# Two lags of a software-pipelined slot-attention kernel: the MLP half's low product at two steps, the attention half's LayerNorm apply at five

### What does this kernel compute?

```python
x_in = ln(ctx); k = x_in @ wk + bk; v = x_in @ wv + bv
slots = q_mu + exp(q_logsig) * ln(x)
for _ in range(3):
    prev = slots
    q = ln(slots) @ wq + bq                                        # lnq
    attn = softmax(k @ q^T / scale, over slots) + 1e-8
    attn = attn / sum(attn, over rows)
    slots = (attn^T @ v) @ wu + bu + prev
    h = ln(slots) @ w1 + b1                                        # lnm
    slots = gelu(h) @ w2 + b2 + slots
    slots = ln(slots + cond)                                       # lnp
x = x + slots
x = x + layernorm(gelu(ln(x) @ tern(W_fc)^T)) @ tern(W_proj)^T     # lnf
```

### What was edited?

MLP items have their low product, its sum, statistics and coefficients at lag 2 instead of 3, and their apply at 3 instead of 4; attention items keep their low product at 3 and have their apply at 5 instead of 4. `staged` gives the items that a step has at such a pair of lags: at step 10 of a round there are two low products (attention item 7 and MLP item 0), at step 18 none. The following stages shift by a step with it: `Y` (or `X`) at 4 instead of 5 (3 instead of 4 in the last round), the `S` shift at 5 instead of 4, lnq's statistics and apply three and two steps before the transposes instead of two and one, lnf one step earlier, and the feed-forward part at step 16 instead of 17.

```diff
+LOW, APPLY = (3, 2), (5, 3)
+Q_STATS, Q_APPLY = 3, 2
...
-        FFN_STEP = STEPS + 1
+        FFN_STEP = STEPS
...
+        def staged(t, s, lags, last):
+            found = [item(t, s, lag, last) for lag in lags]
+            return [it for half, it in enumerate(found) if it and it[1] == half]
# POOL: coefficients, Y or X, lnq's coefficients, the shift of S
-                if it := item(t, s, 3, last):
+                for r, half, b in staged(t, s, LOW, last):
                     ln_coef(pool, lnp if half else lnm, r * B + b, b, shift=not half)
...
-                if it := item(t, s, 4 if last else 5, last):
+                if it := item(t, s, 3 if last else 4, last):
...
-                if it := item(t, s, -2, last):
+                if it := item(t, s, -Q_STATS, last):
...
-                if it := item(t, s, 4, last):
+                if it := item(t, s, 5, last):
# ACT: the applies, lnq's apply
-                if it := item(t, s, 4, last):
-                    r, half, b = it
+                for r, half, b in staged(t, s, APPLY, last):
...
-                if it := item(t, s, -1, last):
+                if it := item(t, s, -Q_APPLY, last):
# DVE: what follows the low product, lnf
-                if s in (STEPS - 3, STEPS - 1):
+                if s in (STEPS - 4, STEPS - 2):
...
-                it3 = item(t, s, 3, last)
-                fill = it3 and it3[1] == 0
+                tail = staged(t, s, LOW, last)
+                fill = tail and tail[0][1] == 0
...
-                if it := item(t, s, 3, last):
-                    r, half, b = it
+                for at, (r, half, b) in enumerate(tail):
...
+                    fold = chunk is not None and at == 0
# PE: the low product
-                if it := item(t, s, 3, last):
-                    r, half, b = it
+                for r, half, b in staged(t, s, LOW, last):
```

More of the change, by code:

```diff
@@ L460, in rounds @@
                 if last:
-                    if s in (STEPS - 2, STEPS):
-                        k = (s - STEPS + 2) // 2
+                    if s in (STEPS - 3, STEPS - 1):
+                        k = (s - STEPS + 3) // 2
                         ln_coef(pool, lnf, k, k, shift=False)
                     norm_coefs(t, s, last)
-                if it := item(t, s, 4 if last else 5, last):
+                if it := item(t, s, 3 if last else 4, last):
                     r, half, b = it
@@ L477, in rounds @@
                                     .then_inc(y_ready, 1)
-                if it := item(t, s, -2, last):
+                if it := item(t, s, -Q_STATS, last):
                     r, half, b = it
-                    if half == 0 and s + 2 >= STEPS:
+                    if half == 0 and s + Q_STATS >= STEPS:
                         ln_coef(pool, lnq, (r - 1) * B + b, b)
@@ L614, in rounds @@
                                    accum_out=absum[:, k:k + 1]).then_inc(mag_ready, 1)
-                if it := item(t, s, -1, last):
+                if it := item(t, s, -Q_APPLY, last):
                     r, half, b = it
-                    if half == 0 and s + 1 >= STEPS:
+                    if half == 0 and s + Q_APPLY >= STEPS:
                         ln_apply(act, lnq, (r - 1) * B + b, b, Y[:, b], XH[:, b], xq_ready)
@@ L826, in into_ffn @@
                         dve.tensor_copy(lnb_out[:, j], ps_low[0][:, 1, D:2 * D]).then_inc(lnb_copied, 1)
+                if s in (STEPS - 4, STEPS - 2):
+                    k = (s - STEPS + 4) // 2
+                    stats_f(k, k)
                 if s in (STEPS - 3, STEPS - 1):
                     k = (s - STEPS + 3) // 2
-                    stats_f(k, k)
-                if s in (STEPS - 2, STEPS):
-                    k = (s - STEPS + 2) // 2
                     apply_f(k, k)
@@ L839, in rounds @@
                 head = isinstance(t, int) and not last
-                at_q = item(t, s, -2, last)
-                at_q = at_q if at_q and at_q[1] == 0 and s + 2 >= STEPS else None
+                at_q = item(t, s, -Q_STATS, last)
+                at_q = at_q if at_q and at_q[1] == 0 and s + Q_STATS >= STEPS else None
                 def sum_q():
@@ L889, in rounds @@
                         sum_q()
-                        if chunk is not None:
+                        if fold:
                             ternary_below(t * B + k, cut)
```

### Where does the old version spend its time?

How to read it: one execution, slowest core, us unless ns; L and a number is a source line. 1 busy time by engine, 2 the same in 40 slices (tenths; PEclk the granted TensorE clock), 3 DMA queues, 4 the chain that set the end, 5 groups by cost and what they waited for, 6 DMA issues and landing times. The chain is left out here.

```text
span 344.5 us, 6938 instructions
## 1 busy us (share of the span) xinstructions
PE 318.0 (92%) x1758; PEld 260.1 (76%) x1758; DVE 290.9 (84%) x851; ACT 236.0 (69%) x563; POOL 200.4 (58%) x385
## 2 busy tenths in 40 slices
PE   8999999999999879998998979999887899999995
PEld 8887888888788757787887768787764476777774
DVE  2799968898589999696899998996898999999874
ACT  2368986956657768558478587665546888888881
POOL 3168965456657658555577576555552984544331
PEclk9999999999999999999999999999999899999999
DMA  8897000000000000000000000000000000000001
GB/s 287 308 334 326 0 1 2 0 0 3 1 2 1 0 3 2 2 1 0 0 0 1 0 0 1 2 0 2 1 0 0 3 30 34 30 2 28 33 30 61
DMA packets 5310, 13.19 MB, mean 38 GB/s; under 512 B 672, under 2 KB 672, under 8 KB 4896
## 3 DMA queue, kind: packets, MB, share of 16 engines
q1 hardware_dynamic: 4160, 10.88, 8.6%
q10 hardware_dynamic: 1120, 1.98, 1.5%
HBM read 10.76 MB, written 2.10 MB: 37 GB/s over the span
## 5 line engine op out<-in xcount | busy, mean ns | idle before, releaser
L291 DVE BATCH_NORM_STATS2 stats<-S 128x6 f32<-128x256 f32 (+1 forms) x112 | 42.1, 417 | 9.4 <-DMA S<-ctx 3.5
L342 PE MATMUL ps_mid<-XT,wt 128*128 128x256 f32 x192 | 45.8, 382 | 3.4 <-ACT XT L353 3.4
L342 PE MATMUL ps_low<-V,PR 128*128 128x257 f32 x192 | 46.0, 382 | 1.4 <-DVE PR L861 1.4
L342 PE MATMUL ps_mid<-XT,KT 128*128 128x256 f32 x192 | 45.5, 380 | 0.3 <-ACT XT L353 0.3
L342 PE MATMUL ps_low<-wn,GT 128*128 128x256 f32 x192 | 45.2, 379 | 0.0
L342 PEld LDWEIGHTS ps_low<-V,PR 128*128 128x128 f32 x192 | 36.1, 190 | 7.6 <-DVE PR L861 1.8
L318 ACT ACTIVATE XH<-S,lnm_ab 128x256 f32<-128x256 f32 x48 | 26.2, 596 | 21.7 <-POOL lnm_ab L312 21.7
L342 PEld LDWEIGHTS ps_mid<-XT,wt 128*128 128x128 f32 x192 | 34.6, 190 | 8.0 <-ACT GT L637 2.9
L342 PEld LDWEIGHTS ps_low<-wn,GT 128*128 128x128 f32 x192 | 36.4, 190 | 4.9
L307 POOL TENSOR_TENSOR lnp_ab<-lnp_mv,mhalf 128x2 f32<-128x2 f32 x24 | 16.7, 695 | 37.9 <-DVE lnp_mv L299 37.9
L309 POOL TENSOR_TENSOR lnm_ab<-lnm_mv,mhalf 128x2 f32<-128x2 f32 x24 | 17.4, 723 | 36.7 <-DVE lnm_mv L299 36.7
(11 more groups left out here) (124 smaller groups left out, 700.7 us busy)
## 6 DMA issues: line engine op xcount, KB each, us to landing
S<-ctx SPq DMA_DIRECT2D x8, 256.0 KB, 4.2
X<-x SPq DMA_DIRECT2D x8, 256.0 KB, 3.6
out<-X SPq DMA_DIRECT2D x8, 256.0 KB, 2.0
rowv<-rows SPq DMA_DIRECT2D x1, 1920.0 KB, 10.5
wf<-w_fc_t SPq DMA_DIRECT2D x1, 1024.0 KB, 12.1
wf<-w_proj_t SPq DMA_DIRECT2D x1, 1024.0 KB, 14.4
wt<-w_tr ACTq DMA_DIRECT2D x1, 512.0 KB, 4.3
wn<-w_nat ACTq DMA_DIRECT2D x1, 512.0 KB, 5.5
```

The costliest lines, as they stand in the source:

```text
L291: dve.bn_stats(ln.st[:, at, j, 0:6], tiles[:, j]).then_inc(ln.stats_done, 1)
L342: last = pe.matmul(dst(m), lhs_t[:, c, m * P:(m + 1) * P], rhs[:, c, 0:n], start=(c == 0), stop=(c == 1))
```

### How long did it take before?

| | |
|---|---|
| median of 3 runs | 346.77 us |
| the profiled execution, its own time | 346.39 us |
| its span in the trace | 344.5 us |
| PE busy | 318.0 us (92%) |
| DVE busy | 290.9 us (84%) |
| ACT busy | 236.0 us (69%) |
| POOL busy | 200.4 us (58%) |

### Faster or slower?

The kernel now needs 1.4% less time.

The kernel after the change took 342.94 us, the median of 6 runs (340.61 to 343.71), beside 347.06 us before in the same comparison: a ratio of 0.9856, 95% interval 0.9829 to 0.9883, about 5 us less (the two medians are 4.1 us apart). The profiled execution took 340.61 us (span 338.7 us). Executions of one kernel differ by 2 us and more, in part with the mean granted TensorE clock (before: 345.85 to 347.95 us at 0.995 or more, 347.9 to 348.6 us at 0.989 or 0.99; after: 340.61 and 341.06 us at 0.995, 342.89 to 343.71 us at 0.989 or 0.99), so medians of few runs carry that too.

What follows compares the result with a forecast made beforehand. PE was taken to set the time in most rounds, with DVE crowded at round ends and feed-forward entry. Gains of 3.5 and 1.5 us less 1.5 us charged gave -3.5 us: 343.3 us, range 339.5 to 347.5.

Steps and rivals of the forecast that it cites:

- four terms: Across the kernel: round ends 3.5 us gained, feed-forward entry 1.5 us gained, Gelu wait 1.5 us charged, later attention apply almost nothing.
- PE is full there, so the later attention apply alone should bring almost nothing: Attention half: the later apply lifts ACT's 16.1 us of coefficient waits, but with PE full gains almost nothing alone.
- Round ends: Ends of rounds one and two: about half of PE's 7.3 us idle time is taken back, 3.5 us.
- the Gelu loop: Rounds one and two: low product at lag 2 needs its Gelu a step sooner, behind ACT's waiting apply; 1.5 us charged.
- The entry to the feed-forward part: Entry to the feed-forward part: about a quarter of PE's 5.87 us idle time is taken back, 1.5 us.
- The slower side: Rounds one and two: half of 16 MLP items stall PE 0.9 us, 7 us against 5 gained, 349 us; slower 0.20.

### Why was the prediction right in its time, and partly wrong in where it comes from?

The forecast was 343.3 us, 3.5 us less than 346.77; the kernel took 342.94 us, by the ratio of 0.9856 about 5 us less. The direction was right and the size near it, but two of the four terms were not.

The main cause of the measured gain: two kinds of wait of TensorE on ScalarE's queue went or shrank, one at the turn from attention to MLP, one at the end of a round. The rounds, from the first transposes of the first item to those of the last MLP half, went from 164.62 to 159.56 us. The later apply of the attention half is worth 3.0 to 3.2 us of that (161.63 us with it alone, 162.77 us with everything but it). The MLP tail at lag 2 and lnq's lead are worth 1.9 to 2.1 us together (162.77 us without the attention apply, and 159.56 beside 161.63 us with it).

The lengths of TensorE's steps, from one item's transposes to the next one's, say the same: with the moved low product counted at its 1.73 us, the steps around the two turns became 3.5 us shorter, and those around the two round ends 1.6 us. The tail and the lead can't be sized one by one. With the attention apply in place, the tail and the early feed-forward entry without the lead gave nothing (162.04 beside 161.63 us), and the lead then 2.5 us; without it, the tail gave 1.2 us (163.43 us, in a trace in which the clock fell for a moment) and the lead 0.7 us (162.77 us).

Point by point:

- **"PE is full there, so the later attention apply alone should bring almost nothing": the step that failed.** With that apply alone at five steps the kernel took 344.84 us beside 346.84 us (ratio 0.9935, 0.9905 to 0.9965). The premise came from the stretch from 232 to 248 us, which says nothing of this: it lies in the MLP half of the last round, holds at most 1.3 of the 16.1 us that ScalarE waited for these coefficients, and ScalarE does its applies behind the Gelu there. In rounds one and two they stand ahead of it, and at the turns TensorE was not full: it waited 0.96, 0.53 and 1.51 us for copies of `XT` that stood behind ScalarE's wait for coefficients (1.94 us before one apply) and, for two of the three, a table load of 1.28 us. The apply at five steps took these waits from 3.3 to 0.3 us, and the rounds became 2.99 us shorter. The 16.1 us that ScalarE waited was a bad measure of the price either way: 3 us of it reached TensorE.

- **Round ends, forecast as 3.5 us because a low product leaves the crowded queue of VectorE and lnq's apply gets a step of lead: right place and nearly right size, the reason only in part.** Less the 1.5 us charged for the Gelu loop, the forecast here was 2.0 us, and the tail and the lead together brought 1.9 to 2.1 us. The lighter queue by itself didn't show in the time: with the tail moved but lnq and the attention apply left where they were, the kernel took 346.19 us (ratio 0.9985, 0.9962 to 1.0007), its rounds 1.2 us shorter. With only lnq's lead taken out of the changed kernel, TensorE's wait for lnq's apply was back at 7.2 us, beside 7.5 us before and none after the change, and the rounds were 2.5 us longer. So the step between apply and transposes is what takes this wait away. It brings 2.5 us and not 7.5, since TensorE now meets the next waits: 1.41 us at each of two round ends for `XT`, behind ScalarE's table load and exponential, 0.43 us at each for `XT` behind VectorE, and 2.0 instead of 0.7 us in the rounds for the scaled attention weights.

- **The lead without the tail.** With lnq's apply two steps ahead but its statistics where they were, the kernel took 368.14 us: ScalarE waited 42.5 us in 16 waits for coefficients made in the same step. The apply could not move without its statistics; whether the two could move without the low product was not tried.

- **The loop through low product, VectorE, apply and Gelu, charged with 1.5 us: right.** TensorE's matmuls waited 1.1 us for Gelu in the rounds after the change, and not before. The two steps in question are 1.7 us longer than undisturbed ones. The slower side, a stall of 0.9 us at half of the 16 MLP items, didn't come: there were two such waits. With the attention apply undone there were two as well, of 2.2 us together, at the turns.

- **The entry to the feed-forward part, forecast as 1.5 us: not found at an equal clock.** VectorE did use the stretch that was free (11.04 us busy from 232 to 248 us before, 14.25 us in the same stretch of the work after, which begins 5.72 us earlier), yet from the last MLP half to the end it took 131.76 us, 131.84 before; the idle time moved to a wait of 2.75 us for the low parts of the first feed-forward item. With the entry at its old step the kernel took 343.06 us, 0.1 us more; its ratio to the kernel before, 0.9901 beside 0.9856, leaves room for more, but at an equal clock the executions agree.

So the forecast of 5 us in gains less 1.5 in costs came out near the truth in part by luck, through two errors of opposite sign: 1.5 us at the entry that did not show, and 3 us at the turn to the MLP half that it had written off. Only its 2.0 us for the round ends less the Gelu loop came as forecast.

### What carries over to other kernels?

In a software pipeline whose engines issue in order, a lag isn't only slack for its own item: an apply that waits for its coefficients holds whatever stands behind it in that queue, so price a wait by the copies behind it that the bottleneck needs. Look for the bottleneck's idle time in every kind of step, the turns between halves too, and not in a sample of the steady part. Here a lead counted only with producer and consumer in different steps: moving lnq's apply without its statistics cost 21 us, far more than the lead was worth.

### What did the runs show of the hardware?

At the entry to the feed-forward part the granted clock falls for a few microseconds, after stretches in which TensorE has been partly idle, and for how long differs between the kernels' traces. Windows of 2 us, of the kernel with the attention apply alone:

```profile
265.00:267.00 2.00, 0.66 (x4) 0.42 (x4) 2.00 (x3) 2.00 (x6) 2.00 (x3) 1.00 0.00 0
...
269.00:271.00 2.00, 2.00 (x10) 1.60 (x11) 1.76 (x7) 1.29 (x4) 2.00 (x2) 0.50 0.00 0
271.00:273.00 2.00, 2.00 (x12) 1.40 (x10) 0.93 (x1) 0.97 (x3) 1.92 (x4) 0.50 0.01 4
```

0.50 is the lower of the two levels, 1.2 GHz. With the tail and the entry alone the clock fell within the rounds too, after a wait of 2.70 us, and a mid product took 3.49 instead of 1.89 us. This goes with much of the difference between executions of one kernel, which is as large as a part of this change (with lnq's lead undone from 342.43 us at 0.995 to 346.77 us at 0.97). That is why the parts are sized here by the lengths of the rounds, at a clock of 1.00 but for that one kernel, and not by the medians. The Trainium skill, "TensorE: Matmul & The Clock Gate", section "What's actually happening", says that activity releases a throttle on the clock, which has two levels, half and full; the trace agrees, with 0.50 and 1.00.

VectorE's scaling of the attention weights takes about twice as long beside POOL's add into `Y`. From the timelines before the change, POOL's add and VectorE's scaling beside it, and the same scaling with no add beside it:

```profile
118.08 1.53 POOL L476 TENSOR_TENSOR Y<-XH,rowv 128x256 f32<-128x256 f32 x2
```

```profile
118.40 1.36 DVE L861 TENSOR_SCALAR PR<-PR,rinv 128x256 f32<-128x256 f32 x2
...
133.36 0.62 DVE L861 TENSOR_SCALAR PR<-PR,rinv 128x256 f32<-128x256 f32 x2
```

1.36 beside 0.62 us, and so in all four places where it meets that add before the change (1.36 or 1.37 us). The Trainium skill, "SBUF — State Buffer", section "SBUF: two separate sides", says that VectorE, in some of its operations, and GpSimd share one pair of ports as an exclusive lock, and the loser waits; these durations are in line with that, and no run here took the add away to show that it is the cause.
